# Strips, words and late front loads of an eight-core quantised block: transfers in two row parts

### What does this kernel compute?

```python
def reference(x, ...):
    # 1. x = x + ffn0(cond0(x)): a per-sample 64x64 mix of channels, then a 1024x1024 matmul with 6-bit codes
    h = einsum('bct,bcd->bdt', x, W[condition])
    x = x + (einsum('bsk,nk->bsn', h, (unpacked_6bit - zero_point) * scale) + bias)
    # 2. x = x + ffn1(cond1(x)): a causal convolution of length 1024 per channel, then a look-up-table matmul
    u = x * mask                                  # positions before length[b]
    kernel = 2 * einsum('hn,hnl->hl', Cs, exp(dtA * arange(1024))).real
    y = (irfft(rfft(u, 2048) * rfft(kernel, 2048))[..., :1024] + u * D) * mask
    w_l, w_h = table of 16 entries, table of 256 entries, by bit planes of the codes
    out = where(norm(y) > 64, y @ w_h.T, y @ w_l.T) + bias
    return x + out
```

### Which lines change?

The loads of the last two code blocks, of x's quads 2 and 3, of the residual but for its first piece, of the time indices (`mask_row`), all sixteen strips, and the stored combinations of low bits (`four`) are each issued as two transfers, of rows 0 to 87 and of rows 88 to 127. The top words and `hi` words stay one transfer each, but their source has a gap after every 16 rows, so that its slowest dimension has 8 steps instead of 16 or 128. Waits on the semaphores go by the new counts. Nothing of the computation changes.

```diff
@@ -64,6 +64,8 @@
 STORE_FOURS_AT = 2
 LOW_WORDS_AT = (5, 7)
 X_OUT = 3
+PARTS = (slice(0, 88), slice(88, P))
+APART = 8
 RAWS = (0, 2, 1, 3)
 SLOT = (0, 2, 3, 1)
 UPC = KT // 2
@@ -280,26 +282,30 @@
             def load_raw(n):
 
                 gi, half = divmod(n, 2)
-                sp.dma_start(q_raw[:, 4 * half:4 * half + 4, 4 * gi:4 * gi + 3, :], ins["q0"][n]).then_inc(ld_raw[n], 16)
+                for rows in PARTS if n % 2 else (slice(0, P),):
+                    sp.dma_start(q_raw[rows, 4 * half:4 * half + 4, 4 * gi:4 * gi + 3, :],
+                                 ins["q0"][n, rows]).then_inc(ld_raw[n], 16)
 
             def load_quad(j):
 
                 if j >= 2:
                     sp.wait_ge(mix_mm, j - 1)
                 for i in range(4):
-                    x = ins["x"][4 * j + i]
-                    if j % 2:
-                        sp.dma_start(xin_w1[j][:, 4 * i:4 * i + 4, :],
-                                     x.rearrange("p (a n) -> p a n", a=4)).then_inc(ld_x[1][i], 16)
-                    else:
-                        sp.dma_start(xin[i][:], x).then_inc(ld_x[0][i], 16)
+                    for rows in PARTS if j >= 2 else (slice(0, P),):
+                        x = ins["x"][4 * j + i, rows]
+                        if j % 2:
+                            sp.dma_start(xin_w1[j][rows, 4 * i:4 * i + 4, :],
+                                         x.rearrange("p (a n) -> p a n", a=4)).then_inc(ld_x[1][i], 16)
+                        else:
+                            sp.dma_start(xin[i][rows], x).then_inc(ld_x[0][i], 16)
 
 
             def load_xt(n):
 
                 s = (slice(0, 2), slice(2, KT // 2), slice(KT // 2, KT))[n]
                 sp.wait_ge(oh_ok, (2, 2, 3)[n])
-                sp.dma_start(x1t[:, s], ins["xt"][:, s]).then_inc(ld_xt[n], 16)
+                for rows in PARTS if n else (slice(0, P),):
+                    sp.dma_start(x1t[rows, s], ins["xt"][rows, s]).then_inc(ld_xt[n], 16)
 
             load_quad(0)
             sp.dma_start(lut_rest[:, LUT_PIECES[1]], ins["lut"][:, LUT_PIECES[1]]).then_inc(ld_lut1, 16)
@@ -318,7 +324,8 @@
             sp.dma_start(kpad[:, 0:P], zeros[:]).then_inc(kp_zero, 16)
 
             sp.wait_ge(ht_mm, QUADS)
-            sp.dma_start(mask_row[:], ins["iota"]).then_inc(ld_iota, 16)
+            for rows in PARTS:
+                sp.dma_start(mask_row[rows], ins["iota"][rows]).then_inc(ld_iota, 16)
             sp.wait_ge(k_ev, 1)
             for i in range(4):
 
@@ -341,9 +348,11 @@
                     sp.wait_ge(conv_mm, d // TOGETHER - 1)
                 if X_OUT <= d < 8:
 
-                    sp.wait_ge(ld_t[d - X_OUT], 16)
-                src = bass.AP(tensor=kpad.tensor, offset=d * (P + T) + 1, ap=[[1, P], [1, T]])
-                sp.dma_start(toep(d).rearrange("p k m -> p (k m)"), src).then_inc(ld_t[d], 16)
+                    sp.wait_ge(ld_t[d - X_OUT], 32)
+                for rows in PARTS:
+                    src = bass.AP(tensor=kpad.tensor, offset=d * (P + T) + 1 + rows.start,
+                                  ap=[[1, rows.stop - rows.start], [1, T]])
+                    sp.dma_start(toep(d)[rows].rearrange("p k m -> p (k m)"), src).then_inc(ld_t[d], 16)
 
             for o in range(OT - 1):
                 sp.wait_ge(yo_ok, o + 1)
@@ -384,7 +393,7 @@
             def add(n):
 
                 if n in (0, 2, KT // 2):
-                    pool.wait_ge(ld_xt[(0, 2, KT // 2).index(n)], 16)
+                    pool.wait_ge(ld_xt[(0, 2, KT // 2).index(n)], 32 if n else 16)
                 pool.wait_ge(added_ok, n + 1)
                 g.tensor_tensor(rows_of(n), rows_of(n), added[n % 2][:], ALU.add).then_inc(xb_ok, 1)
 
@@ -468,10 +477,14 @@
                     act.wait_ge(oh_ok, c - 1)
                     g0, n = CHUNKS[c]
 
-                    top = bass.AP(tensor=ins["lo_top"].tensor, offset=g0 * 32, ap=[[0, FOURS], [NG * 32, 2 * GO], [1, n * 32]])
+                    words = NG * 32
+                    top = bass.AP(tensor=ins["lo_top"].tensor, offset=g0 * 32,
+                                  ap=[[(P // APART + 1) * words, APART], [words, P // APART], [1, n * 32]])
                     act.dma_start(lo_words[c % 2][:, 1, 0:n * 32], top).then_inc(ld_lo[c % 2], 16)
-                    four = bass.AP(tensor=four_dram.tensor, offset=g0 * 32, ap=[[NG * 32, FOURS * GO], [0, 2], [1, n * 32]])
-                    act.dma_start(lo_words[c % 2][:, 0, 0:n * 32], four).then_inc(ld_lo[c % 2], 16)
+                    for rows in PARTS:
+                        four = bass.AP(tensor=four_dram.tensor, offset=g0 * 32 + rows.start // 2 * words,
+                                       ap=[[words, (rows.stop - rows.start) // 2], [0, 2], [1, n * 32]])
+                        act.dma_start(lo_words[c % 2][rows, 0, 0:n * 32], four).then_inc(ld_lo[c % 2], 16)
 
             def load_hi(c):
 
@@ -479,7 +492,7 @@
                     if c >= 3:
                         act.wait_ge(picked, UNIT_OF_END[c - 3])
                     act.dma_start(hi_words[c % 3][:].rearrange("p k t o -> p (k t o)")[:, 0:HI_W[c]],
-                                  ins["hi"][:, sum(HI_W[:c]):sum(HI_W[:c + 1])]).then_inc(ld_hi[c % 3], 16)
+                                  ins["hi"][:, 0:P // APART, sum(HI_W[:c]):sum(HI_W[:c + 1])]).then_inc(ld_hi[c % 3], 16)
 
             def load_direct(c):
 
@@ -770,7 +783,7 @@
             def mix(j):
 
                 for i in range(4):
-                    pe.wait_ge(ld_x[j % 2][i], 16 * (j // 2 + 1))
+                    pe.wait_ge(ld_x[j % 2][i], 16 + 32 * (j // 2))
                 for half in range(2):
                     for i in range(4):
                         last = mm(ps[32 * i:32 * i + 32, half, :], wbd[:, 4 * j + i, :],
@@ -853,7 +866,7 @@
                 if q:
                     pe.wait_ge(y_ok, q)
                 for i in range(TOGETHER):
-                    pe.wait_ge(ld_t[TOGETHER * q + i], 16)
+                    pe.wait_ge(ld_t[TOGETHER * q + i], 32)
                 for j in range(KT):
                     if q == 0:
                         pe.wait_ge(x1m_ok, KT + 1 + j)
@@ -948,7 +961,7 @@
                 dst = lo[:, 0, :]
                 if c >= DIRECT:
 
-                    dve.wait_ge(ld_lo[c % 2], 32 * ((c - 1) // 2))
+                    dve.wait_ge(ld_lo[c % 2], 48 * ((c - 1) // 2))
                     stt(dst, lo[:, 1, :], code_mask[:, LOW - 1:LOW], dst, ALU.bitwise_xor, ALU.bitwise_and)
                     return
                 for k in which:
@@ -1030,7 +1043,7 @@
             def unpack(n):
 
                 gi, half = divmod(RAWS[n], 2)
-                dve.wait_ge(ld_raw[RAWS[n]], 16)
+                dve.wait_ge(ld_raw[RAWS[n]], 32 if RAWS[n] % 2 else 16)
                 halves = q_raw[:, 4 * half:4 * half + 4, 4 * gi:4 * gi + 4, :].bitcast(U16)
                 ts(halves[:, :, 3], halves[:, :, 0], 6, 63, ALU.logical_shift_right, ALU.bitwise_and)
                 dve.drain()
@@ -1246,7 +1259,7 @@
             lower, upper = (x1t[:, i * OT:(i + 1) * OT, :].rearrange("p k r -> p (k r)") for i in range(2))
             v.copy_predicated(lower, half_sel[:].to_broadcast([P, OT * R]), upper)
 
-            dve.wait_ge(ld_iota, 16)
+            dve.wait_ge(ld_iota, 32)
             ts(mask_row[:], mask_row[:], len_f[:], None, ALU.is_lt)
             dve.drain()
             spread_due()
@@ -1305,6 +1318,12 @@
 def reversed_blocks(a):
 
     return a.reshape((KT, P) + a.shape[1:])[:, ::-1].swapaxes(0, 1)
+
+
+def rows_apart(a):
+
+    a = a.reshape(APART, P // APART, -1)
+    return np.concatenate([a, np.zeros_like(a[:, 0:1])], 1)
 
 
 def layout(inputs, rg, cg):
@@ -1350,13 +1369,13 @@
     hi = np.tile(hi.transpose(3, 0, 2, 1), (8, 1, 1, 1))
     low = lo[0:LOW - 1].reshape(LOW - 1, GQ, GO, GO, 32).transpose(3, 1, 0, 2, 4)
     m["lo_planes"] = low.reshape(P, LOW - 1, P)
-    m["lo_top"] = np.repeat(lo[LOW - 1].transpose(1, 0, 2).reshape(GO, NG * 32), 2, 0)
+    m["lo_top"] = rows_apart(np.tile(np.repeat(lo[LOW - 1].transpose(1, 0, 2).reshape(GO, NG * 32), 2, 0), (FOURS, 1)))
     his = []
     for g0, n in CHUNKS:
         his.append(np.ascontiguousarray(hi[..., g0 * GO:(g0 + n) * GO]).reshape(P, -1).view(np.int32))
     for c, (g0, n) in enumerate(CHUNKS[:DIRECT]):
         m[f"lo{c}"] = lo[:, g0:g0 + n].transpose(2, 0, 1, 3)[GROUP_OF].reshape(P, LOW, n * 32)
-    m["hi"] = np.concatenate(his, 1)
+    m["hi"] = rows_apart(np.concatenate(his, 1))
     m["const_all"] = side_by_side(
         np.eye(P, dtype=np.float32), np.ones((P, P), np.float32), np.tile(lengths.reshape(1, B), (P, 1)),
         (np.arange(KT)[None] * P + (P - 1 - p)[:, None]).astype(np.int32), chan0,
```

### What does the profiler show before the change?

How to read it: one execution, slowest core, us unless ns; L and a number is a source line. 1 busy time by engine, 2 the same in 40 slices (tenths; PEclk the granted TensorE clock), 3 DMA queues, 4 the chain that set the end, 5 groups by cost and what they waited for, 6 DMA issues and landing times.

```text
span 258.5 us, 9339 instructions; the slowest of 8 cores (253.5 to 258.5 us)
## 1 busy us (share of the span) xinstructions
PE 225.4 (87%) x4138; PEld 186.4 (72%) x4138; DVE 166.2 (64%) x380; ACT 95.2 (37%) x219; POOL 45.6 (18%) x63
## 2 busy tenths in 40 slices
PE   3657677799996997978479999999999999999994
PEld 3644664797985997968477585748468888888884
DVE  3876984779999779894816984474755794222202
ACT  3628266195454672624122037060347301012000
POOL 1005700041221402020000002400006920007000
PEclk9997578689998699997959999999999999999999
DMA  7999999996542320227989463180200001001011
GB/s 179 300 311 325 288 273 322 330 328 192 141 86 82 65 62 3 54 46 146 163 273 250 161 158 96 41 307 8 63 3 3 3 3 43 3 0 43 0 41 42
DMA packets 19016, 33.83 MB, mean 131 GB/s; under 512 B 1920, under 2 KB 14480, under 8 KB 18848
## 3 DMA queue, kind: packets, MB, share of 16 engines
q1 hardware_dynamic: 12160, 24.49, 31.1%
q10 hardware_dynamic: 6816, 8.75, 13.8%
HBM read 31.06 MB, written 2.17 MB: 129 GB/s over the span
## 4 chain that ended last, share of the span: by engine, by line
PE 56%; DVE 19%; DMA 11%; DVEq 7%; issue 5%; SPq 1%; ACT 1%; POOL 0%; ACTq 0%; POOLq 0%
PE ps L743 17%; PE ps L900 17%; PE ps L865 13%; DMA xin<-in_x 6%; PE ps L830 5%; DVE ps L996 5%; DMA lo_direct<-in_lo 5%; DVE onehot L978 3%; DVEq L995 2%; PE ps L876 2%; DVE x1t L1223 2%; DVE y_sb L1261 1%; PE ps L776 1%; DVE lo_direct L960 1%; DVE front L938 1%
## 5 line engine op out<-in xcount | busy, mean ns | idle before, releaser
L743 PEld LDWEIGHTS ps<-bd,onehot 128*128 128x128 fp8e4 x3072 | 82.2, 97 | 24.7 <-issue 17.0
L743 PE MATMUL ps<-bd,onehot 128*128 128x36 bf16 x3072 | 85.5, 181 | 16.1 <-issue 6.4
L996 DVE COPY_PREDICATED ps<-hi_words,ps 128x384 f32<-128x384 uint8 (+1 forms) x132 | 50.9, 388 | 33.5 <-PE ps L743 26.1
L579 ACT ACTIVATE w<-ps 128x96 f32<-128x96 f32 (+1 forms) x88 | 16.9, 245 | 113.8 <-DVE ps L996 113.5
L900 PE MATMUL ps<-xc,w_hi 128*128 128x512 f32 (+1 forms) x144 | 42.6, 373 | 0.0
L830 PE MATMUL ps<-ht,q_t 128*128 128x256 f32 x256 | 39.4, 317 | 2.9 <-issue 1.6
L830 PEld LDWEIGHTS ps<-ht,q_t 128*128 128x128 f32 x256 | 37.0, 222 | 4.1 <-ACT q_t L546 1.8
L865 PE MATMUL ps<-strips,x1m 128*32 128x512 f32 (+3 forms) x336 | 32.4, 487 | 0.0
L447 POOL TENSOR_TENSOR w_lo<-w,w_hi 128x1024 fp32r<-128x1024 f32 x8 | 19.2, 2431 | 70.2 <-ACT w_hi L605 70.2
L900 PEld LDWEIGHTS ps<-xc,w_hi 128*128 128x128 f32 x144 | 26.1, 189 | 4.4 <-issue 0.2
L900 PE MATMUL ps<-xc,w_lo 128*128 128x512 f32 (+1 forms) x72 | 26.3, 366 | 0.0
(11 more groups left out here) (127 smaller groups left out, 198.3 us busy)
## 6 DMA issues: line engine op xcount, KB each, us to landing
strips<-kpad SPq DMA_DIRECT2D x14, 512.0 KB, 6.8
xin<-in_x SPq DMA_DIRECT2D x8, 512.0 KB, 14.6
w<-in_x SPq DMA_DIRECT2D x8, 512.0 KB, 10.8
q_raw<-in_q SPq DMA_DIRECT2D x4, 768.0 KB, 18.3
lo_direct<-in_lo ACTq DMA_DIRECT2D x2, 960.0 KB, 12.4
lo_words<-in_lo_top ACTq DMA_DIRECT2D x8, 192.0 KB, 4.5
lo_words<-four_dram ACTq DMA_DIRECT2D x8, 192.0 KB, 5.2
hi_words<-in_hi ACTq DMA_DIRECT2D x10, 144.0 KB, 6.4
```

The source lines that it names most:

```text
L579: last = a.activation(w1[:, l, t:t + 2, s], view[:, :, :, leaf], ACT.Copy)
L743: last = mm(ps[:, 4 + 2 * u + i, k * GO * LW:(k + 1) * GO * LW], onehot[c % 2][:, k, t + i, :], bd[c % 2][:, part, k, :], start=(part == 0 ...
L996: last = v.copy_predicated(view[:, :, :, 0:w], masks[:, l].unsqueeze(3).to_broadcast([P, 2, k, w]), view[:, :, :, w:2 * w])
```

### How fast was the old version?

| what | value |
|---|---|
| time before, median of 2 runs | 260.94 us (260.54 to 261.35) |
| the profiled execution, its own time | 260.31 us |
| its span, slowest core (core 5) | 258.5 us |
| spans of the eight cores | 258.4, 254.7, 254.6, 258.2, 254.4, 258.5, 257.2, 253.5 us |
| TensorE busy in the span | 225.4 us (87%) |
| VectorE busy | 166.2 us (64%) |
| DMA | 33.83 MB, mean 131 GB/s |

### What was predicted before the run?

From 116 us TensorE, almost never idle, was taken to set the end. About 4 us of stop and 1.6 us of clock back, minus some 1 us of slower starts, gave about -4.6 us: 256.3 us, range 251.5 to 261.5.

### Faster or slower?

Change in run time: +3.4%.

| what | before | after |
|---|---|---|
| time, median | 261.5 us (10 runs) | 270.04 us (11 runs) |
| ratio after to before | | 1.0337 (95%: 1.0298 to 1.0375) |
| profiled execution, its own time | 260.31 us | 271.21 us |
| its span, slowest core | 258.5 us | 269.4 us |
| spans of the cores | 253.5 to 258.5 us | 261.2 to 269.4 us |

A forecast was written before the change was run, and what follows sets the result against it.

The forecast's parts named there:

- With some microseconds of slack for the last used quad: Front, x loads (14.6 us): cut in row parts they may land later, with some microseconds of slack for the last used quad.
- some 1 us of slower starts: Cost term of the sum: transfers in parts start slower, some 1 us taken off the expected gain.
- Four microseconds back from the stops: TensorE during the strips: instruction blocks pass on freed DMA engines; about 4 us of the slowest core's 5.34 us stop returns.
- Strips half as long again, mostly hidden: Strip loads: landing takes 3.4 us more than 6.8 us, mostly hidden since the convolution starts only at 139.85 us.
- The strongest way to the other side, 267 us: Stops stay; strips and x land half as long again later, 3.4 us for strips, as much in front; slower given 0.10.
- The engine numbers: DMA: by the skill page row parts use the lowest 11 and 10 engines, words 8; no trace shows the numbers.

### Why was the prediction wrong?

Forecast were 256.3 us, 1.8% less than the 260.94 us of before; measured were 270.04 us, 3.4% more (1.0298 to 1.0375), outside the range of 251.5 to 261.5.

**Main cause.** The late loads of the front (codes, residual, x quads 2 and 3), cut into 88 and 40 rows, keep the sixteen DMA engines only partly at work, and a store of ScalarE's queue that its own next step waits for lands late. On core 5 SyncE stood 14.37 us, from 29.9 us on, in the issue of four code transfers that had taken 1.48 us whole, and later 16.81 us in the issue of quad 3, which had taken 4.29. From 60 to 70 us, with quad 3 on its way, the engines' share was 0.73 at 209 GB/s, where the same loads cut by columns had 0.93 at 296. The store of the bit combinations, which ScalarE waits for in order, landed 12.67 us after its issue instead of 5.4, and ScalarE rounded quad 2 at 83.80 us instead of 71.46. With these loads alone put back whole, the kernel took 1.0055 of before (1.0015 to 1.0095); with them cut by columns, in just as many transfers, 1.002 (0.9966 to 1.0073). In both the store took 5.0 to 6.1 us by core. With these loads alone cut by rows in the kernel before, it took 1.0222 (1.0005 to 1.044) and the store 11.0 to 14.2 us.

**"With some microseconds of slack for the last used quad": the step that failed.** The prediction let the cut x loads land later and took it that this costs nothing, as the last quad has slack. It looked only at whether x itself came in time, and in the sum priced the front's delay within "some 1 us of slower starts". For x itself the slack was there: quad 3's last piece landed at 82.1 us on core 5 (64.7 before), and in every core TensorE mixed it 2.9 us or more after that. But it mixed it 8.2 us later than before in the mean of the cores, 2.4 us after ScalarE had turned to quad 2, and for that ScalarE waits for the store of the combinations. The prediction did not ask what else rides on the same engines, and so left this store out. Between 31 and 60 us the share on core 5 was 0.99 before (0.98 to 1.00 by core up to 45 us): there was next to no slack on the DMA side for a form that uses fewer engines. Another load of ScalarE's queue, the third lo_direct load, came late as well (15.93 us after its issue instead of 11.91), but it landed as late with the front cut by columns (47.97 us; 47.76 in the change), where no time was lost, so it is not the cause.

**Four microseconds back from the stops: not as a gain.** The prediction read TensorE's stops in the strips' time, which no semaphore explains, as waits for instruction blocks, and expected the slowest core to get back 4 us of them and 1.6 us of clock. The stops were real, and they may be waits for instructions; nothing here proves what they are. In the full change those between 115 and 145 us did shrink, from a mean of 5.1 us per core to 2.2. But 1.9 us of new stops came between the convolution's start and the last stage, where there had been 0.1, so that after 100 us 4.1 of 5.2 us were left: the sum's largest term, 4 us plus 1.6 us of clock, was about 1 us of stops in all. Nor does the shrinking follow from the form of strips and words. With both as changed and the front loads whole, 4.4 us stayed in that stretch and the kernel took 1.0055 of before; with the strips alone in parts, 3.8 us stayed and it took 0.997 (0.9909 to 1.003). With the change's row parts but the words from sixteen groups, only 0.8 us stayed, and it still took 1.0312 (1.0218 to 1.0405). Whether the instructions come over the freed engines is open; no run showed it.

**Strips half as long again, mostly hidden: hidden, yes.** The prediction expected a strip to land 3.4 us later and the convolution not to notice. With only the strips in parts the DMA share in their time fell on core 3 (0.94 to 0.78), the convolution's matmuls had 0.0 us of idle time before them, and the time stayed. How long a strip in 88 and 40 rows takes to land is not in the traces.

**The strongest way to the other side, 267 us.** This was the case that the stops stay and that strips and front each cost 3.4 us more (which added up is 267.7 us). It came near the measured time, but partly by luck: the strips cost nothing, and the front cost over twice its part, through the store and not through x itself.

**The engine numbers.** After the change the busy share between 45 and 75 us was 0.70 to 0.80 on core 5, and the same bytes took only 5% more engine time; that is what a part of the engines would give. The Trainium skill, page "DMA: Bandwidth & Descriptors", section "Why a DMA increments its semaphore by 16 and not by 1", puts a copy of 88 rows on the lowest eleven engines and one of 40 on the lowest ten; an estimate from that page is twelve rows on ten of the engines where whole loads put eight on sixteen, a share of at most 128 / (12 x 16) = 0.67 when nothing else runs. The traces agree in size (0.73 from 60 to 70 us on core 5) and, by their semaphore events, with the numbers of engines: a whole load raised its semaphore in 16 steps, one in 88 and 40 rows in 23, and one of words from eight groups in 9, which is eleven and ten, or eight, and one step more for each transfer. For the first cut code block on core 5, whose two parts went out at 29.87 and 30.86 us, two steps come at 31.10 and 32.32 us and the other 21 from 43.66 us on. In even halves it was 32 steps for two parts. Which engines work, no row shows.

**Cutting in even halves does not mend it.** With 64 and 64 rows instead of 88 and 40 everywhere, and the words from sixteen groups, the engines of core 5 were fully busy between 45 and 60 us, moved 250 GB/s, and the kernel took 1.0244 (1.0163 to 1.0325). The same bytes held the sixteen engines for 37.3% of a span of 269.1 us, which is 100.4 us, and 80.4 us before. Part of that loss comes behind the front (60.7 us from the convolution's start to the last stage, 57.7 before). The Trainium skill, page "SBUF — State Buffer", section "Door 1: The DMA port swizzle", says that rows 0 to 63 reach only half of the sixteen ports; the trace agrees in so far as the same bytes took 25% more engine time than before, though no row shows a port.

### What carries over to other kernels?

Look at the DMA share of the stage before you change the form of its loads. Here it was 0.99, the loads that used fewer engines lengthened the queue, and the price fell on what shares the engines, a store of another queue. If a load has to come in parts, cut it by columns, with all 128 rows in each part; here that cost nothing that could be measured (1.002), where the kernels with all cuts by rows took 2.4 and 3.4% more. And a stop with no releaser is a symptom: test the supposed cure on it alone before you pay for it elsewhere.

### What did the runs show that I had not expected?

- Two ways to lose by rows look quite different: parts of 88 and 40 rows show a low share and nearly the old engine time per byte (0.73 and 209 GB/s from 60 to 70 us, 5% more per byte in all), parts of 64 and 64 a full share and far more engine time per byte (1.06 and 250 GB/s from 45 to 60 us, 25% more).
- The time to issue tells of a standing queue: on core 5 four code transfers took 14.37 us to issue in 88 and 40 rows, 4.05 us in even halves, 2.75 us by columns.
- A late landing on the chain of waits need not cost time. With the front loads cut by columns, the third lo_direct load landed 5.8 us later than before on core 5, and TensorE mixed quad 3 some 4 us later in the mean of the cores; at the last stage it was only 1.9 us behind (in one profiled execution of each), and the kernel took 1.002.
- In the change, quad 3's lag of 8 us was not made up again: the last stage still started 6.5 to 12.6 us later, core by core.
